# A six-attention transformer chain on eight cores: GpSimd's key spreading and features moved behind VectorE operations, and four matmuls of the first attention moved in TensorE's order

## The chip, the cores and the metric

The kernel runs on the eight cores of one Trainium2 chip. Every core computes two of the sixteen sequences, with all weights loaded by itself, and the cores don't talk to each other. A core has TensorE for matrix products (PE in the profile), VectorE (DVE), ScalarE (ACT), GpSimd (POOL) and SyncE (SP), which here only issues DMA transfers. The engines run their own instruction lists and meet through semaphores.

The metric is the time on the device in microseconds (us) of the slowest core. Before the change the median of three runs is 88.29 us (88.19 to 88.39).

## The reference

Activations `x` are 16 sequences of 64 tokens with 128 features; the context has the same shape. All attentions have 16 heads of 8 features. In order:

- Block L0: layer norm, self-attention with rotary positions and a causal mask (called sa0 in the kernel), residual; layer norm, cross-attention to the context with rotary positions (ca0), residual; layer norm, a two-layer network of 512 hidden units with gelu (ff0), residual.
- Block L1: layer norm of stream and of context, cross-attention (ca1), residual; a two-layer network with silu (ff1), residual.
- Block L2: a score for each token, the best 10 tokens of a sequence attend to the context (ca2) and are replaced by the result.
- Block L3: layer norm, self-attention (sa3), layer norm, cross-attention (ca3), residuals; layer norm, a mixture of 8 experts of 512 hidden units with the best 2 for each token.

```
h = ln(x, ln1);  q, k, v = h@wq+bq, h@wk+bk, h@wv+bv;  rope(q), rope(k)
s = q k^T, masked with -inf where key > query;  x = x + softmax(s) v @ wo + bo
h = ln(x, ln2);  q from h, k and v from the context y;  rope;  x = x + softmax(q k^T) v @ wo + bo
h = ln(x, ln3);  x = x + gelu(h@fc1_w + fc1_b) @ fc2_w + fc2_b
...                                             # L1, L2, L3 likewise
```

## The kernel before

Everything is float32 with features on the 128 partitions and the core's 128 tokens (two sequences of 64) along the free dimension. The order of the work is written out by hand: each engine has one list of instructions, with waits on semaphores between them, and nothing plans it at build time.

TensorE's list sets the order of the whole. It begins with warm-up matmuls on zeros (`keep_warm`, line 795; their results are read by nobody). Then comes the first layer norm. `centre` is a matrix that subtracts the mean, and `mean_of` one that takes the mean. The variance is built in one PSUM area by two matmuls: `open_variance` (line 819) puts epsilon there, `close_variance` (line 827) adds the mean of the squares that ScalarE made. Line 1016 is the first centring matmul. ScalarE takes logarithm and exponential of the variance (lines 412 and 414), VectorE makes the features in two steps, `feat_a` (line 592) and `feat` (line 594).

An attention is in this order: `score` makes the scores of both sequences in four PSUM banks, two banks a sequence (line 881). For ca0, ca1 and ca3 the query bias was put there before (line 855), for sa0 the causal mask, by `mask_scores(s)` for the two banks of sequence s (line 866). VectorE takes the row maxima (line 610) and subtracts them for three banks (line 616), ScalarE for bank 1 (line 446). TensorE transposes (line 971), ScalarE takes the exponentials (line 454), and TensorE makes denominators and outputs from them (line 988). VectorE takes reciprocals (line 634) and multiplies (line 637, `heads_out`). `between` puts work of later stages into the gaps of TensorE. `open_join` (line 804) begins the next centred stream from what GpSimd prepared as `stream_next` (line 331), and `join_heads` (lines 811 to 815) adds the projected heads.

Queries and keys of sa0 and ca0 are rotated on VectorE (lines 600, 601, 682 to 690). For ca0 the queries are multiplied with the norm's root last (line 692), and that signals `queries_ready` for the second time. The features of ff0 are the second to signal `feat_ready`.

GpSimd's list holds small work beside the path: key spreading (line 341, one copy of the keys for each of four head slots, for the matmuls of the scores), norm gains on weights (line 322), bias additions to the stream (line 331), the normalized context (lines 364 to 368). It is strictly in order:

```
add_bias("ca0", small("ca0", "bo"))
pool.tensor_scalar(ctx3_feat[:, :], ctx_hat[:, :], col("ctx3", "g"), col("ctx3", "b"), ...)
gain("ca1", "q")
add_bias("ff0", col("ff0", "bo"))
spread_keys("ca1")
```

VectorE copies the weights of ff0's centred second layer (`w2c_sb`, line 703) right behind ff0's features. ScalarE loads a table for the activation of ff0 (line 405) ahead of its four activations (line 460), which follow the matmuls of line 1075. Line 1079 is the second layer.

Of the kernel before, what the change touches and what calls it, by code (L numbers as in the profile page):

```python
# [18 lines left out]
D = 128  # L19
# [3 lines left out]
STRIPS, HALVES, PAIRS, EVENS = 2, 2, 2, 2  # L23
SLOTS = PAIRS * EVENS
ROWS = SLOTS * HD
BANKS = SEQS_CORE * STRIPS
# [71 lines left out]
LATE_N = _at  # L98


WARM = {"start": 12, "first square": 3, "first root": 3}
WARM_HEADS = {"sa0": 0, "ca0": 0, "ca1": 4, "ca2": 0, "sa3": 2, "ca3": 2}
WARM_ROOT = {"sa3": 6, "moe": 7}
WARM_FF1 = 2
# [2 lines left out]
def build(nc, x_in, ctx_in, weights, w2t_in, mlp_w, moe_w1, moe_w2, moe_b2, router_w, cols, moe_cols, early, late, out):  # L107
    with ExitStack() as ctx:
# [35 lines left out]
        squares, logs, root = sb("squares", [P, P]), sb("logs", [P, P]), sb("root", [P, P])  # L144
# [101 lines left out]
        def col(name, which):  # L246
            i = COLS.index((name, which))
            return cols_sb[:, i:i + 1]

        def small(name, which):  # L250
            i = SMALL.index((name, which))
            return small_sb[:, i:i + 1]
# [48 lines left out]
        def _(pool):  # L301
# [22 lines left out]
            def add_bias(join, bias):  # L324

                n = JOINS.index(join)
                src = x_first
                if n > 0:
                    pool.wait_ge(stream_copied, n)
                    src = stream  # L330
                pool.tensor_scalar(stream_next[:, :], src[:, :], bias, None, ALU.add).then_inc(next_ready, 1)  # L331

            def spread_keys(name):
                if name == "ca0":
                    pool.wait_ge(keys_roped, 2)
                    link(pool.tensor_tensor(rope_k[:, 2], rope_k[:, 0], rope_k[:, 1], ALU.add))
                    src = rope_k[:, 2].rearrange("p s q -> p (s q)")
                else:
                    pool.wait_ge(keys_raw_ready, CROSS.index(name) + 1)
                    src = keys_raw[:, CROSS.index(name)]  # L340
                pool.tensor_tensor(keys[:, ATTNS.index(name)], spread(src, SLOTS), slots(), ALU.mult).then_inc(keys_pool_spread, 1)
# [23 lines left out]
            pool.wait_ge(ctx_hat_ready, 1)  # L365
            pool.tensor_scalar(ctx1_feat[:, :], ctx_hat[:, :], col("ctx1", "g"), col("ctx1", "b"), ALU.mult, ALU.add).then_inc(ctx1_ready, 1)
            add_bias("ca0", small("ca0", "bo"))
            pool.tensor_scalar(ctx3_feat[:, :], ctx_hat[:, :], col("ctx3", "g"), col("ctx3", "b"), ALU.mult, ALU.add).then_inc(ctx3_ready, 1)
            gain("ca1", "q")
            add_bias("ff0", col("ff0", "bo"))  # L370
            spread_keys("ca1")
            add_bias("ca1", col("ca1", "bo"))
            gain("sa3", "q")
# [186 lines left out]
        def _(dve):  # L560
            v = nc.vector
# [98 lines left out]
            v.memset(ident_base[:, :], 0.0).then_inc(bases_made, 1)  # L660
            v.memset(mean_of[:, :], 1.0 / D)
            v.memset(eps_col[:, :], LN_EPS).then_inc(sums_made, 1)

            dve.wait_ge(cols_loaded, 16)
            features("sa0", 1)
            dve.wait_ge(ident_made, 1)
            dve.wait_ge(late_loaded, 16)
            v.tensor_copy(ident16[:, :], ident[:, :])
            v.memset(mean16[:, :], 1.0 / D)
            v.memset(huge16[:, :], 2.0 ** 113)  # L670
            v.tensor_copy(causal16[:, :], table("causal")).then_inc(mask_made, 1)
            dve.wait_ge(early_loaded, 16)
            dve.wait_ge(k_projected, 1)
# [116 lines left out]
        def _(pe):  # L790
            mm = nc.tensor.matmul

            def keep_warm(count, bank):
                for _ in range(count):
                    mm(bank[0:BLOCK_F, WARM_N:2 * WARM_N], zeros16[:, :].broadcast_to([P, BLOCK_F]), zeros16[:, :].broadcast_to([P, WARM_N]), start=True, stop=True)  # L795

            def has_norm(join):
                return join in CENTRED

            def open_join(join):  # L800

                n = JOINS.index(join)
                pe.wait_ge(next_ready, n + 1)
                mm(ps_centred, centre[:, :], stream_next[:, :], start=True, stop=False)  # L804
# [12 lines left out]
            def open_variance():  # L817

                mm(ps_variance, mean_of[:, :], eps_col[:, :].broadcast_to([P, P]), start=True, stop=False)  # L819
# [21 lines left out]
            def project_values(name, src, ps):  # L841
                for s in range(SEQS_CORE):
                    for e in range(EVENS):
                        heads = slice(e * SEQ, (e + 1) * SEQ)
                        ins = mm(ps[heads, s * SEQ:(s + 1) * SEQ], src[:, s * SEQ:(s + 1) * SEQ], weight(name, "v")[:, heads], start=True, stop=True)
                ins.then_inc(v_projected, 1)
# [13 lines left out]
                mm(ps[:, 0:P], ident[:, :], col("sa0", "b" + which).broadcast_to([P, P]), start=True, stop=False)  # L860
                mm(ps[:, P:2 * P], ident[:, :], col("sa0", "b" + which + "r").broadcast_to([P, P]), start=False, stop=False)

            def mask_scores(s):
                later = causal16[:, :].rearrange("p (o k) -> p o k", o=1).broadcast_to([P, SLOTS, SEQ])
                for b in range(s * STRIPS, (s + 1) * STRIPS):
                    mm(ps_s[:, b, 0:SLOTS * SEQ], ident16[:, :], later, start=True, stop=False)

            def score(name):
                a = ATTNS.index(name)
                opened = name not in ("ca2", "sa3")  # L870
                for s in range(SEQS_CORE):
                    if s == 1 and name == "sa0":
                        mask_scores(1)
                    if s == 1 and name == "ca3":
                        bias_scores(name, (1,))
                    if name == "sa3":
                        pe.wait_ge(keys_placed, s + 1)
                    for g in range(STRIPS):
                        for h in range(HALVES):
                            r = slice((g * HALVES + h) * ROWS, (g * HALVES + h + 1) * ROWS)  # L880
                            ins = mm(ps_s[h * SEQ:(h + 1) * SEQ, s * STRIPS + g, 0:SLOTS * SEQ], queries[r, s],  # L881
                                     keys[r, a, s].rearrange("p t k -> p (t k)"), start=not opened, stop=True)
                        ins.then_inc(scores_ready, 1)
# [18 lines left out]
            def between(name, at):  # L902
# [12 lines left out]
                    mm(ps_k[:, 2 * P:3 * P], turned_weight("ca0", "k"), ctx_sb[:, :], start=True, stop=True).then_inc(k_projected, 1)  # L915
                if name == "sa0" and at == "last":
                    mm(ps_u[:, 2 * P:3 * P], mean_of[:, :], ctx_squares[:, :], start=True, stop=True).then_inc(ctx_variance_ready, 1)
                    project_values("ca0", ctx_sb, ps_q[:, 3 * P:4 * P])
                    pe.wait_ge(folds_act_copied, 1)
                if name == "ca0" and at == 0:  # L920
                    fold_output("ca0", fold_b).then_inc(folds_made, 1)
                    pe.wait_ge(w_loaded["ca1"], 16)
# [37 lines left out]
            def attention(name):  # L960
# [33 lines left out]
                    pe.wait_ge(folds_copied, 1)  # L994
                else:
                    pe.wait_ge(small_copied, a + 1)
                if has_norm(name):
                    open_join(name)
                if name == "sa0":

# [9 lines left out]


            pe.wait_ge(sums_made, 1)
            open_variance()
            pe.wait_ge(centre_made, 1)
            pe.wait_ge(x_loaded, 16)
            mm(ps_centred, centre[:, :], x_first[:, :], start=True, stop=True).then_inc(centred_ready, 1)
            keep_warm(WARM["first square"], ps_s[:, 3])
            close_variance("sa0")
            keep_warm(WARM["first root"], ps_s[:, 3])
# [20 lines left out]
            fold_output("sa0", fold_b)  # L1040
            fold_bias("sa0", "bo", 0).then_inc(small0_made, 1)
            pe.wait_ge(mask_made, 1)
            mask_scores(0)
            pe.wait_ge(keys_act_spread, 1)
            pe.wait_ge(keys_pool_spread, 1)
            pe.wait_ge(queries_ready, 1)
# [245 lines left out]
```

## Time and profile before

| what | us |
|---|---|
| median of 3 runs | 88.29 (88.19 to 88.39) |
| the profiled execution's own time | 88.94 |
| span of its slowest core, core 1 | 87.0 |
| spans of the other cores | 85.7 to 86.6 |
| busy: TensorE, VectorE, ScalarE, GpSimd | 79.8, 43.5, 47.7, 20.9 |

The span runs from the first to the last instruction of a core. TensorE is busy for 92% of it, but warm-up matmuls count as busy and the ends of matmuls are modelled, so that says little on where time is lost. A line of the timeline has start, duration, engine, line of the kernel, operation, what it writes and reads, shapes and count. Where the engine was idle before it, brackets tell how long and what ended the idle time. Several like instructions in a row are merged, with their count. A matmul in float32 is two instructions.

### The profile page before, as it was taken

The numbers are of one execution on the slowest core, as the hardware profiler recorded it, in microseconds if no ns is written. First come the engines' busy times: TensorE is split into PE (matmuls) and PEld (weight loads), VectorE is DVE, ScalarE is ACT, GpSimd is POOL, SyncE is SP. The second block draws the span as 40 slices with busy tenths as digits, with TensorE's granted clock in tenths as the row PEclk, the third lists the DMA queues.
The fourth block names the chain that finished last, engine by engine and source line by source line (L and its number), as shares of the span: only waits on it lengthen the run. The fifth ranks groups of instructions, "written<-read, shape, count | busy, mean of one in ns | idle before, by whom it ended". The sixth has DMA issues, their size and how long they took to land.

```text
span 87.0 us, 2468 instructions; the slowest of 8 cores (85.7 to 87.0 us)
## 1 busy us (share of the span) xinstructions
PE 79.8 (92%) x1001; PEld 62.5 (72%) x1001; DVE 43.5 (50%) x143; ACT 47.7 (55%) x144; POOL 20.9 (24%) x42
## 2 busy tenths in 40 slices
PE   5999899989987999989999889999999899999980
PEld 4659578756676976659667657765478799998970
DVE  2005697557665245670496569852961373111220
ACT  0524647623828761896865144612634988874650
POOL 3550632991007019007045620002000000000000
PEclk9999999999999999999999999999999999988899
DMA  1799899999999200000000000000000000000001
GB/s 26 152 234 288 223 308 362 269 316 354 316 320 331 117 8 0 0 8 0 0 0 0 8 0 0 0 0 8 0 8 0 0 0 0 0 0 8 0 0 30
DMA packets 2906, 8.03 MB, mean 92 GB/s; under 512 B 712, under 2 KB 1616, under 8 KB 2640
## 3 DMA queue, kind: packets, MB, share of 16 engines
q1 hardware_dynamic: 2464, 7.57, 27.8%
q10 hardware_dynamic: 432, 0.32, 1.8%
q8 instruction: 8, 0.13, 0.6%
q14 instruction: 2, 0.02, 0.1%
HBM read 7.82 MB, written 0.07 MB: 91 GB/s over the span
## 4 chain that ended last, share of the span: by engine, by line
PE 68%; DVE 18%; ACT 6%; issue 3%; POOL 2%; DVEq 0%; POOLq 0%
PE ps_s L1152 9%; PE ps_s L971 7%; PE ps_s L988 5%; PE ps_k L1162 5%; PE ps_s L795 5%; PE ps_q L1162 4%; DVE row_max L610 4%; PE ps_s L881 4%; PE ps_k L827 3%; DVE rden L634 3%; PE ps_x L813 2%; ACT shifted L446 2%; PE ps_k L819 2%; PE ps_x L804 2%; ACT root L414 2%
## 5 line engine op out<-in xcount | busy, mean ns | idle before, releaser
L549 ACT ACTIVATE hid_e<-ps_s,moe_cols_sb 128x128 f32<-128x128 f32 x32 | 11.4, 368 | 3.6 <-PE ps_s L1152 2.0
L1152 PE MATMUL ps_s<-feat,moe_sb 128*128 128x128 f32 x64 | 12.5, 286 | 0.3 <-DVE feat L594 0.3
L446 ACT ACTIVATE shifted<-ps_s,row_max 128x64 f32<-128x64 f32 x24 | 5.6, 315 | 9.5 <-DVE row_max L610 9.5
L610 DVE TENSOR_REDUCE row_max<-ps_s 128x4 f32<-128x256 f32 x24 | 9.0, 416 | 3.2 <-PE ps_s L881 3.2
L1152 PEld LDWEIGHTS ps_s<-feat,moe_sb 128*128 128x128 f32 x64 | 9.9, 201 | 0.6 <-DVE feat L594 0.6
L971 PE MATMUL ps_s<-ident,shifted 128*128 128x128 f32 x48 | 9.3, 297 | 0.5 <-ACT shifted L446 0.2
L454 ACT ACTIVATE probs_t<-ps_s 128x256 f32<-128x256 f32 x24 | 8.7, 386 | 1.8 <-PE ps_s L971 1.8
L405 ACT ACT_TABLE_LOAD x6 | 7.7, 1283 | 2.2 <-issue 2.1
L634 DVE RECIPROCAL rden<-ps_s 128x64 f32<-128x64 f32 x12 | 6.6, 558 | 3.6 <-PE ps_s L988 3.6
L881 PE MATMUL ps_s<-keys,queries 32*64 32x256 f32 x96 | 6.9, 386 | 1.1 <-ACT queries L527 0.4
L971 PEld LDWEIGHTS ps_s<-ident,shifted 128*128 128x128 f32 x48 | 5.0, 144 | 3.0 <-ACT shifted L446 1.1
L616 DVE TENSOR_TENSOR shifted<-ps_s,row_max 128x256 f32<-128x256 f32 x18 | 7.0, 415 | 0.0
L795 PE MATMUL ps_s<-zeros 128*32 128x256 bf16 x31 | 5.9, 344 | 0.9 <-POOL zeros L310 0.9
L418 ACT ACTIVATE squares<-ps_x 128x128 f32<-128x128 f32 x6 | 1.7, 278 | 9.1 <-PE ps_x L813 7.5
L1162 PE MATMUL ps_q<-moe_sb,hid_e 128*128 128x128 f32 x32 | 6.5, 288 | 0.0
L1162 PE MATMUL ps_k<-moe_sb,hid_e 128*128 128x128 f32 x32 | 6.1, 288 | 0.0
L881 PEld LDWEIGHTS ps_s<-keys,queries 32*64 32x64 f32 x96 | 3.2, 130 | 3.6 <-DVE queries L692 0.7
L331 POOL TENSOR_SCALAR stream_next<-stream,cols_sb 128x128 f32<-128x128 f32 x3 | 1.8, 605 | 15.5 <-DVE stream L574 15.5
L574 DVE TENSOR_TENSOR stream<-ps_u,stream_next 128x128 f32<-128x128 f32 x8 | 2.3, 289 | 6.0 <-PE ps_u L1103 2.3
L988 PE MATMUL ps_s<-probs_t,late_sb 128*32 128x64 f32 x192 | 5.1, 224 | 0.0
L1162 PEld LDWEIGHTS ps_q<-moe_sb,hid_e 128*128 128x128 f32 x32 | 5.1, 202 | 0.0
L1162 PEld LDWEIGHTS ps_k<-moe_sb,hid_e 128*128 128x128 f32 x32 | 4.9, 199 | 0.2
(227 smaller groups left out, 154.3 us busy)
## 6 DMA issues: line engine op xcount, KB each, us to landing
moe_sb<-in_moe_w SPq DMA_DIRECT2D x2, 2048.0 KB
w_sb<-in_weights SPq DMA_DIRECT2D x4, 320.0 KB, 9.7
mlp_sb<-in_mlp_w SPq DMA_DIRECT2D x2, 512.0 KB, 9.3
w2t_sb<-in_w2t SPq DMA_DIRECT2D x1, 256.0 KB, 6.4
w_sb<-in_weights SPq DMA_DIRECT2D x1, 256.0 KB, 9.0
w_sb<-in_weights SPq DMA_DIRECT2D x1, 192.0 KB, 5.0
late_sb<-in_late ACTq DMA_DIRECT2D x1, 152.0 KB, 4.5
w_sb<-in_weights ACTq DMA_DIRECT2D x1, 128.0 KB, 2.5
```

What stands on the lines that cost most here:

```text
L405: nc.scalar.preload_act_table_set(name)
L446: ins = nc.scalar.activation(shifted[:, ACT_BANK, keys_t], ps_s[:, ACT_BANK, keys_t], ACT.Identity, bias=row_max[:, ACT_BANK, t:t + 1])
L454: nc.scalar.activation(probs_t[:, b], both, ACT.Exp, scale=SCALE).then_inc(probs_ready, 1)
L549: nc.scalar.activation(hid_e[:, e % 2, c, :], ps_s[:, c, 0:P], ACT.Gelu, bias=moe_cols_sb[:, i:i + 1]).then_inc(expert_active, 1)
L610: v.tensor_reduce(row_max[:, b], scores[b % STRIPS], AX_X, ALU.max, negate=(b == ACT_BANK)).then_inc(row_max_ready, 1)
L634: v.reciprocal(rden[:, s], ps_s[:, s * STRIPS, 0:SEQ]).then_inc(den_inverted, 1)
L795: mm(bank[0:BLOCK_F, WARM_N:2 * WARM_N], zeros16[:, :].broadcast_to([P, BLOCK_F]), zeros16[:, :].broadcast_to([P, WARM_N]), start=True, st ...
L881: ins = mm(ps_s[h * SEQ:(h + 1) * SEQ, s * STRIPS + g, 0:SLOTS * SEQ], queries[r, s], keys[r, a, s].rearrange("p t k -> p (t k)"), start=n ...
L971: ins = nc.tensor.transpose(ps_s[:, b, at:at + HALVES * SEQ], shifted[:, b, j * BLOCK:(j + 1) * BLOCK], ident[:, :])
L988: ins = mm(ps_s[k * BLOCK_F:(k + 1) * BLOCK_F, s * STRIPS + (what is not None), 0:SEQ], cells[:, h * HALF_F:h * HALF_F + BLOCK_F], probs_t ...
L1152: mm(ps_s[:, c, 0:P], moe1_sb[:, e, c * P:(c + 1) * P], feat[:, :], start=True, stop=True).then_inc(expert_hidden, 1)
L1162: ins = mm(ps_e[e % 2][:, 0:D], hid_e[:, e % 2, c, :], moe2_sb[:, e, c, :], start=(c == 0), stop=(c == CH - 1))
```

## The change

- The list of warm-ups: three become two in "first square". TensorE's first layer norm: `open_variance()` moves from ahead of the first centring matmul to behind it.
- VectorE: two memsets (`mean16`, `huge16`, used in ca2) move from behind the first features to its first instructions.
- The causal mask: `mask_scores` opens all four banks at once, ahead of the first scores, instead of two there and two between the scores of the two sequences.
- The join of sa0: `open_join("sa0")` and the wait for ScalarE's copies of the folds move ahead of the value projection of ca0.
- GpSimd: it waits for the second `queries_ready` ahead of `ctx3_feat`, and for the second `feat_ready` ahead of the key spreading of ca1.

```diff
-WARM = {"start": 12, "first square": 3, "first root": 3}
+WARM = {"start": 12, "first square": 2, "first root": 3}
...
             add_bias("ca0", small("ca0", "bo"))
+
+            pool.wait_ge(queries_ready, 2)
             pool.tensor_scalar(ctx3_feat[:, :], ctx_hat[:, :], col("ctx3", "g"), col("ctx3", "b"), ALU.mult, ALU.add).then_inc(ctx3_ready, 1)
             gain("ca1", "q")
             add_bias("ff0", col("ff0", "bo"))
+
+            pool.wait_ge(feat_ready, 2)
             spread_keys("ca1")
...
             v.memset(eps_col[:, :], LN_EPS).then_inc(sums_made, 1)
+            v.memset(mean16[:, :], 1.0 / D)
+            v.memset(huge16[:, :], 2.0 ** 113)
 
             dve.wait_ge(cols_loaded, 16)
             features("sa0", 1)
             dve.wait_ge(ident_made, 1)
             dve.wait_ge(late_loaded, 16)
             v.tensor_copy(ident16[:, :], ident[:, :])
-            v.memset(mean16[:, :], 1.0 / D)
-            v.memset(huge16[:, :], 2.0 ** 113)
...
-            def mask_scores(s):
+            def mask_scores():
                 later = causal16[:, :].rearrange("p (o k) -> p o k", o=1).broadcast_to([P, SLOTS, SEQ])
-                for b in range(s * STRIPS, (s + 1) * STRIPS):
+                for b in range(BANKS):
                     mm(ps_s[:, b, 0:SLOTS * SEQ], ident16[:, :], later, start=True, stop=False)
...
-                    if s == 1 and name == "sa0":
-                        mask_scores(1)
...
                     mm(ps_u[:, 2 * P:3 * P], mean_of[:, :], ctx_squares[:, :], start=True, stop=True).then_inc(ctx_variance_ready, 1)
+
+                    pe.wait_ge(folds_act_copied, 1)
+                    open_join("sa0")
                     project_values("ca0", ctx_sb, ps_q[:, 3 * P:4 * P])
-                    pe.wait_ge(folds_act_copied, 1)
...
-                if has_norm(name):
+                if has_norm(name) and name != "sa0":
                     open_join(name)
...
             pe.wait_ge(sums_made, 1)
-            open_variance()
             pe.wait_ge(centre_made, 1)
             pe.wait_ge(x_loaded, 16)
             mm(ps_centred, centre[:, :], x_first[:, :], start=True, stop=True).then_inc(centred_ready, 1)
+            open_variance()
             keep_warm(WARM["first square"], ps_s[:, 3])
...
-            mask_scores(0)
+            mask_scores()
```

## Rows read from the trace of the kernel before

**Rows 1.** Cores: span from first to last instruction, mean granted TensorE clock.
```profile
core 1: 87.0 us, clock 0.988
```

**Rows 2.** Chain of waits of core 1: start, us, engine, what, line, count.
```profile
0.87 2.74 PE ps_s L795 x12
3.62 0.73 PE ps_k L819 x2
4.34 0.43 PE ps_x L1016 x2
4.77 0.75 PE ps_s L795 x3
5.52 0.63 PE ps_k L827 x2
...
15.41 0.42 PE ps_u L917 x2
...
16.63 0.22 PE ps_u L811 x2
```

**Rows 3.** Timeline of core 1, first 6 us.
```profile
0.72 0.38 SPq L277 DMA_DIRECT2D x_first<-in_x  x1
...
4.87 0.28 ACT L418 ACTIVATE squares<-ps_x 128x128 f32<-128x128 f32 x1 [1.48 <-PE ps_x L1016]
```

**Rows 4.** DMA issues of core 1: KB, median us to landing.
```profile
x_first<-in_x SPq DMA_DIRECT2D x1, 64.0 KB, 2.3
```

**Rows 5.** Timeline of core 2, TensorE's warm-ups behind its first centring matmul.
```profile
4.37 0.51 PE L795 MATMUL ps_s<-zeros 128*32 128x256 bf16 x3
```

**Rows 6.** Timeline of core 1 about the scores of sa0.
```profile
9.64 0.38 PE L866 MATMUL ps_s<-causal,ident 128*128 128x256 bf16 x2
...
10.34 0.66 PE L881 MATMUL ps_s<-keys,queries 32*64 32x256 f32 x8 [0.32 <-DVE queries L601]
...
11.81 0.93 ACT L446 ACTIVATE shifted<-ps_s,row_max 128x64 f32<-128x64 f32 x4 [1.00 <-DVE row_max L610]
...
12.82 0.28 PEld L971 LDWEIGHTS ps_s<-ident,shifted 128*128 128x128 f32 x2
```

**Rows 7.** Timeline of core 1 at the end of sa0.
```profile
14.73 0.30 ACT L485 COPY folded_sb<-ps_x 128x128 f32<-128x128 f32 x1
...
15.05 1.04 POOL L341 TENSOR_TENSOR keys<-rope_k,early_sb 128x512 f32<-128x512 f32 x1
...
15.85 0.29 DVE L637 TENSOR_TENSOR heads_out<-ps_s,rden 128x128 f32<-128x128 f32 x1
```

**Rows 8.** Timeline of core 1, ca0's queries.
```profile
18.28 0.61 POOL L331 TENSOR_SCALAR stream_next<-stream,small_sb 128x128 f32<-128x128 f32 x1
18.57 0.29 DVE L690 TENSOR_TENSOR rope_q<-rope_q 128x128 f32<-128x128 f32 x1
...
18.87 0.44 POOL L368 TENSOR_SCALAR ctx_feat<-ctx_hat,cols_sb 128x128 f32<-128x128 f32 x1
18.99 0.46 DVE L692 TENSOR_TENSOR queries<-rope_q,root 128x128 f32<-128x128 f32 x1
```

**Rows 9.** Timeline of core 1, ff0's features and first layer.
```profile
26.72 1.04 POOL L341 TENSOR_TENSOR keys<-keys_raw,early_sb 128x512 f32<-128x512 f32 x1
...
27.03 1.28 ACT L405 ACT_TABLE_LOAD   x1
...
27.11 0.79 DVE L592 SCALAR_TENSOR_TENSOR feat_a<-centred_sb,cols_sb,root 128x128 f32<-128x128 f32 x1 [0.86 <-ACT root L414]
...
28.14 0.68 DVE L703 COPY w2c_sb<-ps_q 128x512 f32<-128x512 f32 x1
28.28 1.16 PE L1075 MATMUL ps_s<-feat,mlp_sb 128*128 128x128 f32 x8 [0.59 <-DVE feat L594]
...
28.81 0.37 ACT L460 ACTIVATE hid<-ps_s,cols_sb 128x128 f32<-128x128 f32 x1 [0.50 <-PE ps_s L1075]
```

**Rows 10.** Timeline of core 1, sa3's features, the same line with its operands in SBUF.
```profile
52.04 0.35 DVE L592 SCALAR_TENSOR_TENSOR feat_a<-centred_sb,cols_sb,root 128x128 f32<-128x128 f32 x1
```

## The prediction

> **What bounds the kernel now.** I read the cores first: the slowest of the eight, core 1, spans 87.0 us, and the profiled execution took 88.94, that is 1.94 around its span; it lies 0.65 above the median of the runs shown (88.29). The sum below is made against 88.94 and then taken off the median, since all its terms are absolute times inside the span [rows 1]. Next the chain of waits: no single engine bounds the program. The chain goes through TensorE, VectorE and ScalarE by turns, so a step counts only if it is on that chain. The reader should see three stretches. In the first 6 us TensorE runs without a gap, warm-up matmuls included, and everything up to the first variance stands in its queue [rows 2]. In ca0 the chain waits for the product of queries and root, L692, and in ff0 for feat_a, L592; both are VectorE operations whose operands all lie in SBUF, and both are longer than their like elsewhere [rows 8 to 10]. Last I read the timeline around each edit, for what ends next.
>
> **Part 1: epsilon behind the first matmul, one warm-up matmul less.** Before: 12 warm-ups, the epsilon matmul (0.73), the centring matmul (0.43), 3 warm-ups (0.75), the closing matmul (0.63), back to back from 0.87 to 6.15 [rows 2]. The squares on ScalarE were done at 4.87 + 0.28 = 5.15, and the closing matmul began only at 5.52: the queue was late, not ScalarE [rows 2, 3]. After: centring takes the epsilon's place and ends about 0.43 earlier, the squares are done near 4.72, and TensorE has epsilon and two warm-ups before it closes. That is the same queue with one warm-up less, so the gain is one warm-up: 2.74/12 = 0.23 at the lower of the two clock levels (1.2 GHz), 0.51/3 = 0.17 or less at the higher (2.4 GHz) [rows 2, 5]. The cores reach the higher level at different moments: core 2 already in its second warm-ups (0.51 for three), core 1 only behind them (0.75) [rows 2, 5]. The slowest core is the late one, so I take 0.23; bounds 0 and 0.43 (centring comes that much earlier, if the queue counted for nothing). The centring matmul loses its cover: it waits for x, which lands 2.3 after its issue at 0.72, about 3.0, while the warm-ups end at 3.6; 0.6 of slack on core 1 [rows 2 to 4]. Moving the two memsets ahead hides in VectorE's idle time before feat_a of sa0 and cuts nothing: the casts behind which they stood are not on the chain. If they delay GpSimd's making of the centring matrix, TensorE's 12 warm-ups cover it. 0.
>
> **Part 2: the four causal openings as one block.** Two openings (0.38 together) run from 9.64 to 10.02; then TensorE idles 0.32 until the queries are there at 10.34. The other two take another 0.38 at most, to 10.40, less where their starts overlap, so the first scores start where they did or 0.06 later [rows 6]. Behind them the second half of the scores comes about 0.3 earlier. What ends last then is not TensorE: the transposes of bank 1 wait for ScalarE's shift, 11.81 + 0.93 = 12.74, and began to load weights at 12.82 already. So of the 0.3 I keep 0.03; bounds -0.1 (the block runs over the gap) and +0.3 [rows 6].
>
> **Part 3: sa0's join opened ahead.** Four steps run from 15.41: ctx variance, values of ca0, opening, output; the first costs 0.42 and the last 0.22, and the last ends at 16.85 [rows 2]. heads_out is done at 15.85 + 0.29 = 16.14, before TensorE is free, so nothing waits [rows 7]. The change exchanges the second and the third. A full-width matmul behind narrower ones costs 0.42 here, behind another full-width one 0.22; in the new order the opening becomes the cheap one and the output the dear one. Sum 0; bounds -0.2 and +0.2, one such switch either way. The wait for ScalarE's fold copies moves ahead of the values of ca0, which with the output are queued behind it; ScalarE has read the folds at 14.73 + 0.30 = 15.03, TensorE comes there at 15.83 [rows 2, 7]. 0.
>
> **Part 4: GpSimd waits for ca0's queries.** L692 takes 0.46 while GpSimd's ctx3 features (L368, 18.87 to 19.31) run; a like operation, L690, with two SBUF inputs, takes 0.29 [rows 8]. The wait keeps L368 and the gain behind it until after L692, which is directly ahead of the scores on the chain. Gain 0.46 - 0.29 = 0.17; bounds 0 and 0.17. Delayed are L368 (0.44), the gain of ca1 (some 0.6, as the one-scalar L331) and, behind them, ff0's bias. The two end near 20.1 in the changed kernel; ff0's bias needs ca0's stream, which does not exist before ca0's attention is over, and the gain is read behind all of ff0. VectorE's next work, the row maxima, reads PSUM.
> Against what L692 shows stands L690 itself: it ran inside GpSimd's L331 (18.28 to 18.89) and was not lengthened [rows 8]. So not every GpSimd operation holds VectorE up, but L368 with L692 and L341 with L592 look as if they do. The Trainium skill ("SBUF — State Buffer", the part on the shared port pair) says that GpSimd and a VectorE operation with two SBUF inputs take the pair exclusively and that the loser blocks for the whole instruction. By that rule L692 and L592 would lose 0.32 and 0.65, up to GpSimd's recorded ends, and parts 4 and 5 would sum to 0.97 instead of 0.61; the trace gives the smaller figures, and L690 disagrees outright, so the rows decide.
>
> **Part 5: GpSimd waits for ff0's features.** feat_a takes 0.79 at 27.11 inside GpSimd's spreading of ca1's keys (L341, 26.72 to 27.76) [rows 9]. The same line with the same operands and GpSimd silent takes 0.35 [rows 10]. Gain 0.79 - 0.35 = 0.44; bounds 0 and 0.44. Next late would be ScalarE: its table load for the activation ends at 27.03 + 1.28 = 28.31, and its first activation starts at 28.81 after an idle 0.50. With the first matmul 0.44 earlier it starts at 28.37, still behind the load by 0.06. So the whole 0.44 goes through, but not more [rows 9]. The spreading (1.04) now starts with ff0's first matmuls; its reader, ca1's bias matmuls, stands behind both layers of ff0 (the eight matmuls of the first alone take 1.16), a variance and ca1's queries, so it is early enough, and behind the wait on GpSimd stand only this spreading and a bias that needs ff0's stream [rows 9]. It now lies beside the copy of w2c, L703 (0.68), which reads PSUM. heads_out at 15.85, with PSUM and SBUF inputs, ran inside another L341 (15.05 to 16.09) at 0.29, so I cost the new neighbour at 0 [rows 7, 9].
>
> **Sum.** 0.23 + 0.03 + 0 + 0.17 + 0.44 = 0.87. 88.94 - 0.87 = 88.07 for a like execution; from the median 88.29 - 0.87 = 87.42. Behind ff0 every step follows its predecessor by semaphores, so I expect the shift to hold to the end.
>
> **The rivals.**
> Rival A, the start gives nothing: the slowest core is whichever rises latest to the higher clock level or waits for x; then a warm-up less is absorbed. For: the cores differ in the moment of the rise [rows 2, 5]. Against: TensorE has no gap there. 88.29 - 0.64 = 87.65.
> Rival B, GpSimd is not the cause: L690 ran unharmed beside it, and L592 and L692 could be long for another reason. Then the waits change nothing: 88.29 - 0.26 = 88.03; if the start fails too, 88.26, no change. Against: the same line at 0.35 without GpSimd [rows 10].
> Rival C, the new neighbour costs: L703 waits out the whole moved spreading. It would end at 28.14 - 0.44 + 1.04 + 0.68 = 29.42 on the old clock, while its reader on TensorE is due at 28.28 - 0.44 + 1.16 = 29.00: 0.42 late, so part 5 gives 0.02. 88.29 - 0.45 = 87.84 [rows 9].
> Rival D, slower: with one warm-up less and another order at the start, a core comes later to the higher clock level. Then what follows runs at the lower level: a pair of full-width matmuls costs 0.43 instead of 0.22 [rows 2]. Some ten pairs stand between the closing matmul and the scores, so 10 x 0.21 = 2.1 more: 88.29 - 0.64 + 2.1 = 89.75. It turns slower from four such pairs on. Against: TensorE stays busy without a gap, squares being ready before they are wanted. The Trainium skill ("TensorE: Matmul & The Clock Gate", Part 1) says that the gate judges activity in stretches that do not start with the kernel, so that the moment of the rise varies; the different warm-up times of cores 2 and 1 agree.
>
> **How the numbers follow.** Forecast 0.65, A 0.13, B 0.10 (half of it no change), C 0.07, D 0.05. Predicted 87.42. Its own range is 87.2 to 87.6 (part 2 up to 0.1 better, the start between 0.17 and 0.3). For 8 in 10 the range reaches over A and C and most of B: low 87.1 (parts 1 and 2 near their good bounds), high 88.0. A measurement of this kernel can tell about 0.2% (0.18 us) from no change: below 88.11 counts as faster. Forecast, A, C and half of B give 0.90, from which I take 0.03 for a gain that some other wait behind ff0 swallows: faster 0.87, same 0.08, slower 0.05.
>
> **What would show it.** In the changed kernel's timeline: in the first 6 us centring straight behind the 12 warm-ups, then epsilon and two warm-ups, and the closing matmul about 0.23 earlier; four openings in a row and no second block among the scores, with bank 1's transposes still behind ScalarE; the opening ahead of ca0's values, and the output no earlier behind its reciprocals; L692 at 0.29; L592 at 0.35, and ScalarE's first ff0 activation within 0.1 of its table load. GpSimd's L368 and L341 must start behind the VectorE operations that they wait for. The prediction is wrong if L692 or L592 keep their length, if L703 grows beyond 0.7, or if the matmuls of the slowest core stay at the lower level past 7 us.

## The result, and the profile after

The changed kernel is faster by a little: the ratio of its time to the kernel before is 0.9936 (95% interval 0.9909 to 0.9963), that is 88.34 x 0.0064 = 0.57 us less (0.33 to 0.80). Against 0.87 forecast, two thirds came. The executions read 87.69, 87.82, 89.23 and 89.31 against a median of 88.34 before; the last two have single cores some 2 us longer than the others at a full granted clock, are left out of the ratio, and get a part of the experiments to themselves.

The profiled execution took 87.69, of which 85.7 is the span of its slowest core, core 2. Compared with [rows 1] the span is 1.3 shorter, but that is no fair pair: cores 0 to 3 of the profile before had a granted clock of 0.984 to 0.988, core 1 for instance 0.81 between 78 and 82 us where core 2 of the changed kernel had 1.00. So I cut every core into stretches and compared those. Up to ff0's first activation, the stretches behind the first scores agree to 0.02 between the cores of one kernel, whatever the clock did at the end. Line numbers after the change are up to four higher: L592 is L596, L692 is L696, L827 is L831.

| stretch, all eight cores of each profile (us) | before | after |
|---|---|---|
| start of the first feature matmul of sa0 (L1030; L1034 after) | 6.94 to 8.03 | 7.00 to 8.04 |
| from there to the first scores of sa0 | 2.53 to 2.61 | 2.53 to 2.61 |
| first scores to heads_out (L637; L641) | 5.51 to 5.52 | 5.40 to 5.41 |
| heads_out to the rotated queries of ca0 (L690; L694) | 2.72 to 2.73 | 2.72 to 2.73 |
| ca0's last query product (L692; L696) to its scores | 0.51 to 0.53 | 0.34 to 0.35 |
| ca0's scores to ff0's root (L414; L418) | 7.19 to 7.20 | 7.19 to 7.20 |
| ff0's root to its first activation (L460; L464) | 2.11 | 1.73 |
| from there to the end, clock undisturbed (cores 4 to 7 before, all after) | 57.3 | 57.3 |

Three stretches became shorter, by 0.11, 0.17 and 0.38, together 0.66; the stretch with the join kept its length, and the last core starts its features where the last one did before. The rows behind this follow, first the chain of waits of core 2 (start, us, what).

```profile
1.63 6.05 DMA ctx_sb<-in_ctx
...
7.72 0.49 PE ps_u L1031 x2
...
10.02 0.46 PE ps_s L870 x4
...
10.57 0.66 PE ps_s L883 x8
...
15.53 0.42 PE ps_u L919 x2
15.95 0.22 PE ps_x L808 x2
...
16.55 0.42 PE ps_u L815 x2
```

Where [rows 2] has TensorE's queue from the first warm-up on, the chain now begins with a transfer: the load of the context, issued third on SP's queue, lands 6.0 after its issue, and the matmul that centres it (L1031) waits for it. The join at 15.53 has the opening (L808) second and the output (L815) last: the cheap and the dear place are exchanged, as [rows 2] has them in the old order, for the same sum. Next the timeline of core 2 around ca0's queries and around ff0.

```profile
18.40 0.61 POOL L331 TENSOR_SCALAR stream_next<-stream,small_sb 128x128 f32<-128x128 f32 x1
18.69 0.29 DVE L694 TENSOR_TENSOR rope_q<-rope_q 128x128 f32<-128x128 f32 x1
...
19.11 0.29 DVE L696 TENSOR_TENSOR queries<-rope_q,root 128x128 f32<-128x128 f32 x1
...
19.51 0.44 POOL L370 TENSOR_SCALAR ctx_feat<-ctx_hat,cols_sb 128x128 f32<-128x128 f32 x1 [0.50 <-DVE queries L696]
...
26.65 0.31 ACT L418 ACTIVATE root<-logs 128x128 f32<-128x128 f32 x1
...
26.98 1.28 ACT L409 ACT_TABLE_LOAD   x1
...
27.07 0.35 DVE L596 SCALAR_TENSOR_TENSOR feat_a<-centred_sb,cols_sb,root 128x128 f32<-128x128 f32 x1 [0.86 <-ACT root L418]
...
27.52 0.29 DVE L598 TENSOR_SCALAR feat<-feat_a,cols_sb 128x128 f32<-128x128 f32 x1
27.72 0.68 DVE L707 COPY w2c_sb<-ps_q 128x512 f32<-128x512 f32 x1
...
27.86 1.16 PE L1079 MATMUL ps_s<-feat,mlp_sb 128*128 128x128 f32 x8 [0.21 <-DVE feat L598]
27.89 1.04 POOL L341 TENSOR_TENSOR keys<-keys_raw,early_sb 128x512 f32<-128x512 f32 x1 [1.18 <-DVE feat L598]
28.38 1.14 ACT L464 ACTIVATE hid<-ps_s,cols_sb 128x128 f32<-128x128 f32 x4
```

L696 fell from 0.46 to 0.29 and L596 from 0.79 to 0.35 [rows 8, 9]. GpSimd's two operations now start behind them, for the reasons in the brackets. The copy of w2c overlaps the moved spreading (27.89 to 28.40) and kept its 0.68. ScalarE's first activation starts 0.12 behind the end of its table load (26.98 + 1.28 = 28.26).

### The profile page after: what moved, and what is told of

It is laid out like the page before. It is cut to its first block, busy times and chain, and to the rows that moved or that the text cites. A ratio compares the mean times of both kernels' runs of the same rounds, so it can differ in the third digit from the quotient of the medians.

```text
span 85.7 us, 2467 instructions; the slowest of 8 cores (84.7 to 85.7 us)
## 1 busy us (share of the span) xinstructions
PE 78.2 (91%) x1000; PEld 61.5 (72%) x1000; DVE 43.0 (50%) x143; ACT 47.6 (56%) x144; POOL 20.9 (24%) x42
## 2 busy tenths in 40 slices
DMA packets 2906, 8.03 MB, mean 94 GB/s; under 512 B 712, under 2 KB 1616, under 8 KB 2640
## 4 chain that ended last, share of the span: by engine, by line
PE 60%; DVE 17%; ACT 7%; DMA 7%; issue 3%; POOL 2%; SPq 1%; DVEq 0%
PE ps_s L1156 9%; PE ps_s L975 7%; DMA ctx_sb<-in_ctx 7%; DVE row_max L614 5%; PE ps_s L992 5%; PE ps_k L1166 4%; PE ps_q L1166 4%; PE ps_s L883 3%; ACT shifted L450 3%; PE ps_k L831 3%; DVE rden L638 3%; PE ps_x L817 2%; ACT root L418 2%; PE ps_x L808 2%; ACT logs L416 2%
## 5 line engine op out<-in xcount | busy, mean ns | idle before, releaser
L1156 PE MATMUL ps_s<-feat,moe_sb 128*128 128x128 f32 x64 | 12.0, 277 | 0.3 <-DVE feat L598 0.3
L799 PE MATMUL ps_s<-zeros 128*32 128x256 bf16 x30 | 5.4, 332 | 0.9 <-POOL zeros L310 0.9
L331 POOL TENSOR_SCALAR stream_next<-stream,cols_sb 128x128 f32<-128x128 f32 x3 | 1.8, 605 | 13.2 <-DVE stream L578 13.2
L992 PE MATMUL ps_s<-probs_t,values 128*32 128x64 f32 x192 | 4.9, 220 | 0.0
```

Source lines behind the costliest of these rows:

```text
L992: ins = mm(ps_s[k * BLOCK_F:(k + 1) * BLOCK_F, s * STRIPS + (what is not None), 0:SEQ], cells[:, h * HALF_F:h * HALF_F + BLOCK_F], probs_t ...
L1156: mm(ps_s[:, c, 0:P], moe1_sb[:, e, c * P:(c + 1) * P], feat[:, :], start=True, stop=True).then_inc(expert_hidden, 1)
```

## Experiments

Twelve kernels ran, in three groups, each beside the kernel before on one chip. A group's times are compared by their ratio to that kernel; 0.001 is 0.09 us.

### First group: the start, and the two waits

The question of this group is where the missing 0.3 is: in the start, because the last core waits there for something else, or in one of the two waits.

**The change once more.** The same kernel in twelve executions.

> The changed kernel once more, as the yardstick for the three beside it. Its first timing gave 0.9936 of the kernel before (0.57 us less), where the sum of the prediction was 0.87 less. Theory L (the start is lost): the parts behind the start give 0.6 to 0.7 on every core, and the start gives nothing in the time because the slowest core waits there for the context's DMA or rises late to the higher clock level: 0.992 to 0.994 again. Theory S (the sum holds, the first timing was unlucky): 0.990.

Ratio 0.9936 (0.9903 to 0.9968): the same again. Four of the twelve executions again have single cores 1.6 to 2.2 us longer. In the profiled one the last feature matmuls, at 7.98, are those of cores 3 and 6, and in both the context landed 6.0 after its issue.

**The start undone**, all else kept:

```
-WARM = {"start": 12, "first square": 2, "first root": 3}
+WARM = {"start": 12, "first square": 3, "first root": 3}
+            open_variance()          # ahead of the centring matmul
...
-            open_variance()          # behind it
```

> The changed kernel with the epsilon matmul ahead of the centring matmul again and three warm-ups: part 1 undone, all else kept (the memsets stay early). Theory L: same time as the changed kernel within 0.1 us (0.992 to 0.994 of before), and the slowest core again one that waits for the context or rises late. Theory S: 0.23 us slower than the changed kernel (0.993 if that is at 0.990). Third theory (rival D of the prediction, in part): executions in which single cores are some 2 us longer, seen with the changed kernel, come from the start and are gone here.

Ratio 0.9938 (0.9911 to 0.9966): the same gain without the start, and in twelve executions no core came late. TensorE's rows tell why the warm-up was not worth its 0.21. Here are core 6 of this kernel, the last of its cores at the first feature matmul, and then core 6 and core 2 of the changed one.

```profile
4.70 0.82 PE L799 MATMUL ps_s<-zeros 128*32 128x256 bf16 x3
5.45 0.80 PE L831 MATMUL ps_k<-squares,mean_of 128*128 128x128 f32 x2
6.18 0.82 PE L799 MATMUL ps_s<-zeros 128*32 128x256 bf16 x3
...
8.15 0.39 PE L1034 MATMUL ps_k<-feat,w_sb 128*128 128x128 f32 x2
```

```profile
4.70 0.61 PE L799 MATMUL ps_s<-zeros 128*32 128x256 bf16 x2
5.24 0.80 PE L831 MATMUL ps_k<-squares,mean_of 128*128 128x128 f32 x2
5.96 0.66 PE L799 MATMUL ps_s<-zeros 128*32 128x256 bf16 x3
...
7.77 0.39 PE L1034 MATMUL ps_k<-feat,w_sb 128*128 128x128 f32 x2
```

```profile
4.70 0.49 PE L831 MATMUL ps_k<-squares,mean_of 128*128 128x128 f32 x2
...
7.72 0.49 PE L1031 MATMUL ps_u<-ctx_sb,centre 128*128 128x128 f32 x2 [1.00 <-DMA ctx_sb<-in_ctx]
8.04 0.39 PE L1034 MATMUL ps_k<-feat,w_sb 128*128 128x128 f32 x2
```

On a core that rises late to the higher clock level, the closing matmul moved from 5.45 to 5.24, one warm-up, as forecast. But the end is set by the last of eight cores. Core 2 rose early, closed at 4.70, and stood idle for 1.00 until the context was there: it is last, at 8.04, where the last cores of the six profiles with the old start stood at 7.83 to 8.15. Take the queue away and the transfer is next.

**Only the two waits**, in the kernel before:

```
+            pool.wait_ge(queries_ready, 2)     # ahead of ctx3's features
...
+            pool.wait_ge(feat_ready, 2)        # ahead of ca1's key spreading
```

> The kernel before with GpSimd's two waits alone. Prediction: 0.17 + 0.44 = 0.61 us less, 0.9931 of before. Theory L: that is all of the change's gain, so the ratio equals the changed kernel's within 0.1 us. Theory S: 0.26 us slower than the changed kernel. If GpSimd were not the cause of the long feat_a and query product (rival B), no change: 1.000.

Ratio 0.994 (0.9915 to 0.9964), 0.53 us, no late core in eight executions. The two waits alone are within measurement all of the change.

**The context's load ahead of the angle table** on SP's queue, in the changed kernel:

```
+            sp.dma_start(ctx_sb[:, :], ctx_in).then_inc(ctx_loaded, 16)
             sp.dma_start(early_sb[:, :], early).then_inc(early_loaded, 16)
-            sp.dma_start(ctx_sb[:, :], ctx_in).then_inc(ctx_loaded, 16)
```

> The changed kernel with the context's DMA issued ahead of the table of angles on SyncE's queue, 0.45 us earlier. Theory L, where the slowest core waits for the context: no core's context matmul waits for the DMA any more by more than 0.2 us, and the time falls by 0.1 to 0.25 us against the changed kernel (0.990 to 0.992 of before). If it is late clock that makes the slowest core, no change against the changed kernel. If the table of angles then lands too late for the rotation (it lands about 2.3 to 3.5 us after its issue, needed at about 8.5), nothing shows either, as that is far off.

Of six executions, three have late cores again and one had a granted clock of 0.87 on one die, and the two that remain (87.5 and 87.73) give 0.9888 (0.9837 to 0.9938), too few to tell it from 0.9936. The trace shows that other transfers are next. These are two transfers of core 1 (KB, us to landing), and rows of its timeline:

```profile
early_sb<-in_early SPq DMA_DIRECT2D x1, 66.0 KB, 5.9
ctx_sb<-in_ctx SPq DMA_DIRECT2D x1, 64.0 KB, 3.0
```

```profile
7.03 0.46 PE L1034 MATMUL ps_k<-feat,w_sb 128*128 128x128 f32 x2
...
7.78 0.23 DVE L674 CAST ident<-ident 128x128 bf16<-128x128 f32 x1 [0.90 <-DMA late_sb<-in_late]
7.92 0.19 DVE L675 CAST causal<-late_sb 128x64 bf16<-128x64 f32 x1
8.02 0.42 DVE L604 TENSOR_TENSOR rope_k<-ps_k,early_sb 128x256 f32<-128x256 f32 x1
...
8.66 0.45 PE L849 MATMUL ps_u<-w_sb,feat 128*64 128x64 f32 x8 [0.51 <-DMA w_sb<-in_weights]
```

The context came early, no core waited for it any more, and the feature matmul of core 1 started at 7.03. But VectorE then waited 0.90 for `late_sb`, a load on ScalarE's queue that landed 6.1 after its issue, and TensorE 0.51 for the weights of the values, which landed 6.5 after theirs; the scores began 3.01 behind the features instead of 2.6. The angle table landed 5.9 after its issue, and nothing on this core waited for it: L604 follows the operation before it without a wait. On the last core a part of the gain is left: the last `heads_out` of this execution start at 15.70, those of the two profiles of the changed kernel at 15.97 and 15.91.

### Second group: each part alone in the kernel before

**The queries' wait** and **the features' wait**, the first and the second line of the last diff but one:

> The kernel before with GpSimd's wait for ca0's queries alone. Prediction: L692 falls from 0.46 to 0.29, the time by 0.17 us (0.998 of before). Rival (GpSimd is not the cause, or the path there is set elsewhere): L692 keeps 0.46 or the time keeps.

Ratio 0.9977 (0.9955 to 1.0), 0.20 us. In its trace the stretch from the query product to the scores is 0.34 to 0.35 in all eight cores, as in the changed kernel, and no other stretch moved.

> The kernel before with GpSimd's wait for ff0's features alone. Prediction: feat_a falls from 0.79 to 0.35, the time by 0.44 us (0.995 of before). Rival C: the copy of w2c, L703, grows from 0.68 beside the moved spreading, and the time falls by less than 0.2.

Ratio 0.9971 (0.9952 to 0.999), 0.26 us (0.09 to 0.42). In its trace ff0's root to the first activation is 1.73 in all eight cores, so the path is 0.38 shorter; the time's interval holds that, and not quite the 0.44 forecast.

**The openings in one block:**

```
-            def mask_scores(s):
+            def mask_scores():
-                for b in range(s * STRIPS, (s + 1) * STRIPS):
+                for b in range(BANKS):
...
-                    if s == 1 and name == "sa0":
-                        mask_scores(1)
```

> The kernel before with the four causal openings as one block alone. Prediction: 0.03 us less (0.9997), since the transposes of bank 1 wait for ScalarE's shift. From the changed kernel's trace, where the last reciprocal of sa0 starts 4.81 us after the first scores (4.91 in the kernel before), 0.10 us less (0.9989). Rival: all of the 0.3 of the removed gap, 0.9966.

Ratio 0.9996 (0.9981 to 1.001): 0.04 us, nothing that the time can tell. The trace can: first scores to heads_out is 5.40 to 5.41 in all eight cores, 0.11 shorter, as in the changed kernel. Its core 1 about the scores, to be read against [rows 6]:

```profile
9.91 0.60 PE L866 MATMUL ps_s<-causal,ident 128*128 128x256 bf16 x4
...
10.61 1.09 PE L879 MATMUL ps_s<-keys,queries 32*64 32x256 f32 x16
...
12.09 0.93 ACT L446 ACTIVATE shifted<-ps_s,row_max 128x64 f32<-128x64 f32 x4 [1.00 <-DVE row_max L610]
...
13.07 0.20 PEld L969 LDWEIGHTS ps_s<-ident,shifted 128*128 128x128 f32 x2 [0.16 <-ACT shifted L446]
```

The shift's end to the weights' load is 13.02 to 13.07 now, and was 12.74 to 12.82: 2.46 behind the first scores instead of 2.48, and the wait for ScalarE in brackets appears only now. Before, TensorE came to these transposes late by itself, with the matmul at 12.93, 2.59 behind the scores; now it is at 13.07, 2.46 behind.

**The start alone** (one warm-up less, epsilon behind centring, the two memsets ahead):

> The kernel before with the new start alone: centring ahead of epsilon, two warm-ups, the two memsets early. Theory S: 0.23 us less (0.9974). Theory L: within 0.1 us of before (0.999 to 1.001), with the time between the cores' first matmul and their first feature matmul shorter on most cores, but not on the slowest. Third theory: single cores some 2 us longer in some executions, since a core that meets a gap in its start rises later to the higher clock level.

Ratio 0.9995 (0.9972 to 1.0018): 0.04 us. Four of twelve executions have late cores, nine in all. In the profiled one core 1 is last: its context landed 6.5 after the issue and its feature matmul started at 8.48.

### Third group: what brings the late cores

I call a core late when it is 1.5 us or more over the median core of its execution, with no die's clock lowered; the three executions in which one was lowered are left out of the count. Counted over all executions but those of the four kernels that follow:

| start of the kernel | executions with a late core |
|---|---|
| as before (kernel before, all groups) | 1 of 74 |
| as before (start undone, waits only, each of the three parts alone but the start) | 0 of 55 |
| as changed (the changed kernel in both of its sets, the context first, the start alone) | 13 of 33 |

So it is the start that brings them, and not the early memsets, which the kernel with the start undone has too. Theory N: the number of warm-ups between centring and closing decides. Theory O: the order does, since x now has to land earlier. Theory U: neither.

**No warm-ups there**, in the new order (2 to 0 in the list of the first diff):

> The changed kernel with no warm-up between the first centring and the closing matmul (two before). In the runs so far single cores come out about 2 us longer than their neighbours in about a third of the executions of the kernels with the new start, at full granted clock, and in none with the old start. Theory N (the number of warm-ups decides how many cores come late to the higher clock level): with none, most executions have such cores, and the trace shows one: its early matmuls at the lower level to past 8 us; time 89 to 90 us. Theory O (the order does: centring now waits uncovered for x): as frequent as in the changed kernel; the other cores 0.2 to 0.4 us earlier at the closing matmul. Theory U (unrelated to the start): as rare as in the kernel before.

Ratio 1.0074 (1.0016 to 1.0132), and a late core in four of six; two of the four executions behind the ratio have one, so it is no figure for the undisturbed time. In the profiled execution, which is not among them, core 0 also had a granted clock of 0.52 to 0.63 between 24 and 28 us.

**The old order, with two warm-ups:**

> The changed kernel with epsilon ahead of the centring matmul again, but two warm-ups. Theory N: cores 2 us longer as often as in the changed kernel (a third of the executions). Theory O: none in a dozen executions, as with three warm-ups in the old order. Undisturbed time as the changed kernel within 0.1 us.

Ratio 0.9981 (0.9922 to 1.0041), a late core in three of six, one of them among the four behind the ratio.

**The new order, with three:**

> The changed kernel with its new order, but three warm-ups. Theory N: no core 2 us longer in a dozen executions. Theory O: in a third of the executions. Undisturbed time as the changed kernel within 0.15 us: the queue is as long as in the kernel before, and nothing of the start's 0.23 is left.

Ratio 0.9938 (0.9894 to 0.9982), a late core in two of six.

**The new order, with the third warm-up behind the closing matmul** (two and four):

> The changed kernel with the third warm-up not dropped but put behind the closing matmul (four there instead of three). Theory N, if the number up to the features counts: no core 2 us longer, and undisturbed time as the changed kernel. If what counts is only the stretch ahead of the closing matmul, or the order (theory O): a third of the executions as in the changed kernel.

Ratio 0.993 (0.988 to 0.998), a late core in three of six.

Three of these four left a trace with late cores in it: five cores in all that rise late. The clock levels are read from the starts of successive pairs of full-width matmuls: 0.42 or more apart at the lower level (1.2 GHz), 0.22 at the higher (2.4 GHz). The column of the granted clock can't show this: it says 1.00 in both. Core 7 of the kernel with the old order and two warm-ups (span 87.2, its neighbours 84.5 to 85.8):

```profile
3.54 0.80 PE L823 MATMUL ps_k<-eps_col,mean_of 128*128 128x128 f32 x2
4.51 0.77 PE L1020 MATMUL ps_x<-x_first,centre 128*128 128x128 f32 x2 [0.17 <-DMA x_first<-in_x]
5.21 0.61 PE L799 MATMUL ps_s<-zeros 128*32 128x256 bf16 x2
5.75 0.80 PE L831 MATMUL ps_k<-squares,mean_of 128*128 128x128 f32 x2
6.47 0.82 PE L799 MATMUL ps_s<-zeros 128*32 128x256 bf16 x3
...
8.67 0.63 PE L865 MATMUL ps_k<-cols_sb,ident 128*128 128x128 f32 x2
9.10 0.57 PE L1031 MATMUL ps_u<-ctx_sb,centre 128*128 128x128 f32 x2
9.50 0.39 PE L1034 MATMUL ps_k<-feat,w_sb 128*128 128x128 f32 x2
9.73 0.39 PE L1036 MATMUL ps_k<-feat,turned_sb 128*128 128x128 f32 x2
```

It rises at about 9.4. Its neighbour core 4 had the feature matmul at 7.87: 1.63 earlier, 0.51 of it because x landed 3.7 after its issue instead of 2.3 and the closing matmul stood at 5.75 instead of 5.24, the rest from matmuls at the lower level. The spans differ by 1.6, so nothing is made up later. Core 5 of the kernel without warm-ups (span 87.6):

```profile
3.54 0.80 PE L1019 MATMUL ps_x<-x_first,centre 128*128 128x128 f32 x2
4.13 0.64 PE L823 MATMUL ps_k<-eps_col,mean_of 128*128 128x128 f32 x2
4.77 0.80 PE L831 MATMUL ps_k<-squares,mean_of 128*128 128x128 f32 x2
5.50 0.82 PE L799 MATMUL ps_s<-zeros 128*32 128x256 bf16 x3
...
8.55 0.63 PE L1034 MATMUL ps_k<-feat,w_sb 128*128 128x128 f32 x2
8.97 0.64 PE L1036 MATMUL ps_k<-feat,turned_sb 128*128 128x128 f32 x2
9.40 0.63 PE L1038 MATMUL ps_q<-feat,w_sb 128*128 128x128 f32 x2
```

It is at the lower level to the end of these rows, and TensorE had no gap from 3.54 on: x was in time. (Core 3 of the same execution, at 8.58 with its feature matmul, had none either.) Its heads_out come at 17.04, those of core 6, which rose early, at 15.35: 1.69 later. So a late x is not the only way in. Core 6 of the fourth kernel had a gap of 0.28 before centring and its feature matmul at 9.53, 1.74 behind its neighbour core 5; core 4 of the same kernel started centring just as late, at 3.96, and rose early, with that matmul at 7.51. So a gap does not suffice either.

In the same traces two cores came to their features more than a microsecond late in another way. They rose early and waited for the context: core 1 of the fourth kernel 1.49, with the context 7.0 after its issue and the feature matmul at 9.03, and core 0 of the kernel without warm-ups 1.57, with 6.6 and 8.59.

What follows: with two warm-ups the old order has late cores too, so O alone falls. U falls by the table. The form of N that counts the warm-ups up to the features would have had none in the fourth kernel, where three of six had them. The form that counts them ahead of the closing matmul is not shown: the new order with three warm-ups had them in two of six, and two or three of six against one of eleven for the kernel before on that chip do not separate it from a mixture of both. Open remain what TensorE did differently in the cores that rose late, and whether the late cores of the changed kernel itself are of this kind: none of its executions with one was traced, only their size, 1.6 to 2.2, agrees.

Of all kernels run, the one to keep is the second: both waits, the openings in one block, the join opened ahead, and the start as it was. Its median is 87.96 (12 executions), its ratio that of the changed kernel, and none of its cores was late.

## Why the prediction was right and where it was wrong

The time that the ratio gives, 0.9936 x 88.34 = 87.77, lies outside the forecast's own range (87.2 to 87.6) and inside the one for 8 in 10 (87.1 to 88.0), which was drawn so as to reach over rival A. The two waits came as they were reasoned; the start did not.

| term | forecast | stretch in the trace | time of the part alone |
|---|---|---|---|
| 1, start | 0.23 | nothing on the last core | 0.04 (-0.16 to 0.25) |
| 2, openings | 0.03 | 0.11 | 0.04 (-0.09 to 0.17) |
| 3, join | 0 | 0 | not run alone |
| 4, queries' wait | 0.17 | 0.17 | 0.20 (0 to 0.40) |
| 5, features' wait | 0.44 | 0.38 | 0.26 (0.09 to 0.42) |
| sum | 0.87 | 0.66 | 0.57 (0.33 to 0.80), whole change |

That the stretches add up to 0.66, next to the 0.64 that the sum has without the start, is in part luck: part 2 gave 0.08 more and part 5 gave 0.06 less.

**Part 1 failed, and it is most of the miss.** The mechanism was right on its core: one warm-up less, the closing matmul 0.21 earlier. The step that failed is "The slowest core is the late one, so I take 0.23". It took core 1 for the slowest, whose last stretch was 0.9 longer (58.2 against 57.3) at a granted clock of 0.81 near the end; core 6 was last at the first feature matmul (8.03 against 7.73). And it asked which core is slowest at present, and not which is next. For part 5 the prediction asked that and found ScalarE's table load; for part 1 it looked at x alone, never at the context, whose centring stands in the same queue before the first feature matmul. In the profile before the context landed 3.9 to 5.4 after its issue, so that execution did not show it as late; in ten of the twelve other profiles that load it third it took 5.9 to 7.0 on one to three of eight cores. With the old start too: in the kernel with the waits alone core 0 waited 0.61 for the context and was the last at its feature matmul, at 8.11. That is rival A, 87.65, near its result (87.77) and half in its cause: the part in which the slowest core waits for data, with the context in the place of x.

**Part 2** was mis-sized, 0.03 for 0.11, well within its bounds. The wrong reading was that the transposes already waited for ScalarE: 0.08 lay between the shift's end and the load of weights [rows 6], and TensorE was late by itself. The time of the part alone does not tell the two figures apart.

**Part 3** came out as worked: the same four steps, dear and cheap place exchanged, 2.72 before and after.

**Part 4** came out as worked. L696 went to 0.29 and the scores followed 0.17 earlier. GpSimd's delayed features and gain had no reader waiting.

**Part 5** is 0.06 short. L596 did take 0.35 instead of 0.79, but the term was the difference of two durations, and the path runs from start to start: VectorE's next operation began 0.83 behind feat_a's start before (27.94 - 27.11) and begins 0.45 behind it now, since the 0.04 between the recorded end and the next start grew to 0.10. So 0.38. This is that next operation in the profile before, core 1:

```profile
27.94 0.29 DVE L594 TENSOR_SCALAR feat<-feat_a,cols_sb 128x128 f32<-128x128 f32 x1
```

The table load stayed ahead, with 0.12 to spare on core 2.

Rival B fell: each wait alone shortens its operation and its stretch. Rival C fell: L707 kept 0.68 beside the moved spreading.

How GpSimd held VectorE up can be read from the ends. In the profile before, core 1, the query product ended at 18.99 + 0.46 = 19.45, 0.14 after GpSimd's L368 (19.31), and feat_a at 27.11 + 0.79 = 27.90, 0.14 after L341 (27.76) [rows 8, 9]. On all eight cores of that profile the distances are 0.13 to 0.15. And in the kernel with the openings in one block, where L692 started between 0.10 and 0.12 behind L368, it took 0.48 to 0.46: its start moved and its end did not. So the operation that is held up ends about 0.14 behind GpSimd's, and what it loses is 19.31 + 0.14 - (18.99 + 0.29) = 0.17 and 27.76 + 0.14 - (27.11 + 0.35) = 0.44. The Trainium skill ("SBUF — State Buffer", the part on the shared port pair) has the loser block for the whole instruction, and these ends agree. The 0.97 that the prediction worked out from that rule was too much, since it let the whole operation run after GpSimd's end, where only 0.14 of it did.

Which operation is held up is not explained. L694 still runs at 0.29 inside GpSimd's L331, as L690 did before. And on core 4 of the kernel with the start alone GpSimd lost: L368 took 0.55 instead of 0.44, though it started 0.10 ahead, and L692 kept 0.29.

**Rival D**, at a chance of 0.05, is the one I underrated. Its forecast was a core that comes later to the higher level, at 2.1 us, against which stood that "TensorE stays busy without a gap". In 13 of 33 executions with the new start single cores were late by about that; in five cores traced in the third group it is a late rise, worth 1.6 to 2.0 at `heads_out`, and in two of these TensorE had no gap. The Trainium skill ("TensorE: Matmul & The Clock Gate", Part 1) says that the moment of the rise varies with where the judged stretches fall against the kernel's start; the cores of the execution with the old order and two warm-ups, which rise between about 4 and 9.4 us, agree with it.

## What to carry to other kernels

Before a term at the start of a kernel is credited, ask on every core what would be last once it is gone, the transfers included: the time is that of the last of eight, and a different core takes over. An operation on the chain that is long beside a GpSimd operation and short elsewhere was worth a wait here both times, as GpSimd's work had no reader waiting; price it from the start of one operation to the start of the next, not by the durations. A warm-up matmul, or an order, that looks like dead time on the chain may be what keeps the clock's rise early, so count late cores over a dozen executions before it is changed.

## What the hardware showed that was not expected

A core's rise to the higher clock level came past 9.4 us in one core whose TensorE had been busy without a gap from 3.5 on (no warm-ups), and that core comes to `heads_out` 1.69 us behind core 6 of the same execution, while the granted-clock column says 1.00 in both. The 64 KB of the context, issued third on SP's queue, landed 3.7 to 7.0 us after their issue, differing by core and execution; issued second they took 2.6 to 3.7, and the angle table that they overtook took 4.6 to 6.4. A VectorE operation that GpSimd held up ended 0.13 to 0.15 after GpSimd's in every core of the profile before; in one core of another kernel it was GpSimd's operation that was held up, and it ended 0.16 after VectorE's. The next operation on VectorE started 0.04 after the recorded end of feat_a where GpSimd had lengthened it, and 0.08 to 0.11 after the same one undisturbed.
